# Masking transposed local-attention scores: mask products on TensorE against a minimum on VectorE

### What does this kernel compute?

```python
kidx = qpos[:, None] + offs[None, :]                 # offs = -16..16
valid = (kidx >= 1) & (kidx < s)
scores = einsum('bqhd,bqwhd->bhqw', Q * scale, Kw)
scores = where(valid, scores, -1e30)
attn = softmax(scores, axis=-1)
ctx = einsum('bhqw,bqwhd->bqhd', attn, Vw)
...
x = x + attention(xn) + experts(xn)                   # 16 experts, gates from the top 4
```

### Which lines change?

The transposed scores start on their own product; the four products of the identity with the mask table are gone. After exp, VectorE takes the minimum of each probability and a table that holds 3e38 inside the window and 0 outside it, in place, before TensorE weights the values. The table keeps one copy of each mask instead of four. `clip(u)` stands in VectorE's order behind the w2 split and ahead of the hidden split, and the weighting waits for `clipped` instead of `exp_done`.

```diff
@@ tables
-CB16, N_CB16 = spans(("identb", P), ("band_q", 3 * GH * P), ("band_k", 3 * GH * QT),
+CB16, N_CB16 = spans(("identb", P), ("band_q", 3 * GH * P), ("keep_k", 3 * QT),
...
-    band_k = np.broadcast_to(far.transpose(2, 1, 0)[:, :, None, :], (P, 3, GH, QT))
+    keep_k = np.where(band, 3e38, 0.0).transpose(2, 1, 0)
@@ VectorE
+            def clip(u):
+                n = queries(u // 2)
+                dve.wait_ge(exp_done, u + 1)
+                mine = prob[:, u % 2, 0:2 * GH * n].rearrange("p (b q) -> p b q", q=n)
+                v.tensor_tensor(mine, mine, keep_k[:, band(u // 2), 0:n].unsqueeze(1).broadcast_to([P, 2 * GH, n]), ALU.min
+                                ).then_inc(clipped, 1)
...
                 if s:
                     split_w2(s - 1)
+                if 0 <= u < UNITS0:
+                    clip(u)
+                if s:
                     for f in SPLIT_EARLY:
                         split_hidden(s - 1, f)
@@ TensorE, scores_t
-                for i in range(GH):
-                    mm(quad()[:, i, 0:2 * n].rearrange("p (a q) -> p a q", a=2), identb,
-                       band_k[:, band(tile), :].rearrange("p (h q) -> p h q", h=GH)[:, 0:2, 0:n], start=True, stop=False)
                 for a in range(2):
                     for i in range(GH):
                         ins = mm(quad()[:, i, a * n:(a + 1) * n], k_st[row_tile(i), 2 * half + a, QT * tile:QT * tile + P],
-                                 q_st[row_tile(i), 2 * half + a, QT * tile:QT * tile + n], start=False, stop=a == 1)
+                                 q_st[row_tile(i), 2 * half + a, QT * tile:QT * tile + n], start=a == 0, stop=a == 1,
+                                 skip_group_check=True)
@@ TensorE, weigh
-                pe.wait_ge(exp_done, u + 1)
+                pe.wait_ge(clipped, u + 1)
```

More of the change, by code:

```diff
@@ L119, in build @@
         band_q = cb16[:, CB16["band_q"]].rearrange("p (n c) -> p n c", n=3)
-        band_k = cb16[:, CB16["band_k"]].rearrange("p (n c) -> p n c", n=3)
+        keep_k = cb16[:, CB16["keep_k"]].rearrange("p (n c) -> p n c", n=3)
         causal_q = cb16[:, CB16["causal_q"]].rearrange("p (n c) -> p n c", n=SLOTS1)
@@ L255, in build @@
         (qk_full, v_full, v_ready, nat_ready, stackT_full, stack_act, stack_dve, s_full, nm_ready, shiftT_full, shift_ready,
-         t_full, exp_done, pv_full, norm_done, e_full, e_done, o_full, att_written, att_done, att_added, table_in) = sems(
+         t_full, exp_done, clipped, pv_full, norm_done, e_full, e_done, o_full, att_written, att_done, att_added, table_in) = sems(
             "qk_full v_full v_ready nat_ready stackT_full stack_act stack_dve s_full nm_ready shiftT_full shift_ready "
-            "t_full exp_done pv_full norm_done e_full e_done o_full att_written att_done att_added table_in")
+            "t_full exp_done clipped pv_full norm_done e_full e_done o_full att_written att_done att_added table_in")
         (yT_full, x2_ready, xn2_ready, x2T_full, x2T_done, xq_full, xq_ready, xh1_ready, xl1_ready, f_full, f_done, ffn_full, ffn_read,
@@ L1390, in constants @@
     causal_k = causal_q.transpose(3, 1, 2, 0)
-    b16 = {"identb": np.eye(P), "band_q": band_q, "band_k": band_k, "causal_q": causal_q, "causal_k": causal_k}
+    b16 = {"identb": np.eye(P), "band_q": band_q, "keep_k": keep_k, "causal_q": causal_q, "causal_k": causal_k}
     half = HD // 2
```

### Where does the old version spend its time?

How to read it: one execution, slowest core, us unless ns; L and a number is a source line. 1 busy time by engine, 2 the same in 40 slices (tenths; PEclk the granted TensorE clock), 3 DMA queues, 4 the chain that set the end, 5 groups by cost and what they waited for, 6 DMA issues and landing times.

```text
span 225.5 us, 3670 instructions; the slowest of 8 cores (219.5 to 225.5 us)
## 1 busy us (share of the span) xinstructions
PE 209.7 (93%) x1357; PEld 134.7 (60%) x1357; DVE 145.0 (64%) x361; ACT 124.0 (55%) x191; POOL 42.6 (19%) x52
## 2 busy tenths in 40 slices
PE   8579999899999889999999999999898899899993
PEld 8455776666666546666756755655477766553342
DVE  1637687376788876876776776555456986666012
ACT  2114664467976767779779688674501330064650
POOL 7020210222233222422332332242200000000000
PEclk9965999999999999999999999999999999999998
DMA  6697073111216203115312022010000000000000
GB/s 132 119 359 269 6 307 151 54 55 43 93 48 234 93 0 97 44 52 171 144 61 93 6 90 94 0 49 1 0 0 3 0 0 3 0 0 0 0 3 25
DMA packets 7206, 16.35 MB, mean 72 GB/s; under 512 B 899, under 2 KB 1924, under 8 KB 6676
## 3 DMA queue, kind: packets, MB, share of 16 engines
q1 hardware_dynamic: 6724, 15.50, 20.5%
q10 hardware_dynamic: 464, 0.61, 1.8%
HBM read 15.94 MB, written 0.16 MB: 71 GB/s over the span
## 4 chain that ended last, share of the span: by engine, by line
PE 83%; DVE 10%; issue 4%; DMA 2%
PE ps L1036 19%; PE ps L1012 7%; PE ps L1014 6%; PE ps L1013 6%; PE ps L1268 3%; PE ps L1304 3%; PE ps L1316 3%; PE ps L1103 2%; PE ps L1031 2%; PE ps L1141 2%; PE ps L1127 2%; DVE mx L896 2%; DMA x_in<-in_x 2%; PE ps L1033 2%; PE ps L1123 2%
## 5 line engine op out<-in xcount | busy, mean ns | idle before, releaser
L458 ACT ACTIVATE hid_f<-ps,cols 128x512 f32<-128x512 f32 x64 | 42.1, 677 | 33.0 <-PE ps L1014 33.0
L1036 PE MATMUL ps<-hid_f,w_f 128*128 128x512 f32 x96 | 50.3, 609 | 2.4 <-issue 2.4
L1012 PE MATMUL ps<-xh_t,w_l 128*128 128x512 f32 x64 | 39.8, 622 | 0.0
L447 ACT ACT_TABLE_LOAD x26 | 33.4, 1283 | 0.5
L393 POOL TENSOR_TENSOR w_l<-w_f,w_h 128x512 fp32r<-128x512 f32 x16 | 20.4, 1277 | 69.0 <-ACT w_h L413 69.0
L406 POOL TENSOR_TENSOR acc<-acc,prod 128x512 f32<-128x512 f32 x14 | 17.7, 1267 | 50.6 <-DVE prod L661 50.6
L1014 PE MATMUL ps<-xl_t,w_h 128*128 128x512 f32 x64 | 25.7, 402 | 0.0
L1013 PE MATMUL ps<-xh_t,w_h 128*128 128x512 f32 x64 | 25.6, 401 | 0.0
L1036 PEld LDWEIGHTS ps<-hid_f,w_f 128*128 128x128 f32 x96 | 16.7, 188 | 7.7 <-issue 4.7
L674 DVE TENSOR_TENSOR w_l<-w_f,w_h 128x128 fp32r<-128x128 f32 x16 | 20.1, 1256 | 0.5
L896 DVE TENSOR_REDUCE mx<-ps 128x1 f32<-128x512 f32 (+1 forms) x24 | 15.6, 687 | 6.6 <-PE ps L1270 6.0
(11 more groups left out here) (233 smaller groups left out, 336.4 us busy)
## 6 DMA issues: line engine op xcount, KB each, us to landing
w_f<-in_w SPq DMA_DIRECT2D x32, 256.0 KB, 2.9
gate_b<-gates_scratch SPq DMA_DIRECT2D x4, 1024.0 KB, 5.7
cb<-in_c_b SPq DMA_DIRECT2D x1, 960.0 KB, 11.7
wts<-in_wts SPq DMA_DIRECT2D x1, 672.0 KB
turns<-in_c_rope SPq DMA_DIRECT2D x1, 512.0 KB, 12.7
x_in<-in_x SPq DMA_DIRECT2D x1, 256.0 KB, 3.9
wt_loc<-in_wt_loc ACTq DMA_DIRECT2D x1, 256.0 KB, 5.1
wt_cls<-in_wt_cls SPq DMA_DIRECT2D x1, 256.0 KB, 10.3
```

The lines of the kernel that those rows point to most:

```text
L447: nc.scalar.activation(table[:, 1:2], table[:, 0:1], func).then_inc(table_in, 1)
L458: ins = nc.scalar.activation(hid_f[:, u % RING, :], bank(H_BANK + u % 2), ACT.Gelu, bias=b1[:, u:u + 1])
L1012: mm(dst, w1_l[:, s % 2, fs], xh_t[:, :], start=True, stop=False)
L1036: mm(bank(Y_BANK), w2_f[:, s % WBUF, f * P:(f + 1) * P], hid_f[:, u % RING, :], start=f == 0, stop=f == FC - 1).then_inc(chunk_done, 1)
```

### What were the times without the change?

| | |
|---|---|
| time, median of 3 (range) | 227.42 us (227.37 to 228.05) |
| profiled execution: time; span of the slowest core | 227.32 us; 225.5 us |
| spans of the 8 cores | 219.5 to 225.5 us |
| TensorE matmul busy | 209.7 us (93%), 1357 instructions |
| VectorE busy | 145.0 us (64%), 361 instructions |
| ScalarE busy | 124.0 us (55%), 191 instructions |
| GpSimd busy | 42.6 us (19%), 52 instructions |
| chain that ended last | TensorE 83%, VectorE 10%, issue 4%, DMA 2% |

### What happened to the run time?

Change in run time: -1.6%.

The changed kernel took 224.10 us (median of 4, 223.88 to 224.30) against 227.74 us before (median of 4, 227.37 to 228.27). The ratio is 0.984, with a 95% interval of 0.982 to 0.987: 3.6 us, or 1.6%, faster. 225.3 us had been forecast, with a range of 223.3 to 227.6. In the experiments two of thirteen executions of the kernel before (246.5 and 247.9 us) and one of five with the padded table (242.9 us) ran with the granted clock of one die at 0.85 to 0.86, and the medians given for these two kernels are those of the other executions.

A forecast was written before the change was run, and what follows sets the result against it. TensorE was taken to bound the expert slots: masks free 4.8 us, but VectorE after the minimum limits the gain to 11 x 0.2 = 2.2 us, 227.4 - 2.2 = 225.2; predicted 225.3 us, range 223.3 to 227.6.

The forecast's parts named there:

- the limit of the expert slots: Sixteen expert slots: TensorE sets the pace; its matmuls waited little for other engines, 1.4 us in two places for shifts.
- slots with the ternary weights: Slots in which VectorE also makes the ternary weights: gain less than 0.2 to 0.25 us, or nothing.
- The size of the mask products: Ahead of each unit's transposed scores: removing four mask products frees 0.44 us of TensorE.
- The cost of the minimum: VectorE, one per unit on 128x768: about 1.0 us, ending near 88.6, so the weighting doesn't wait for it.
- VectorE as the new limit: Normalisation: VectorE is free at 89.7, TensorE at 89.46, so a slot gains 0.2 to 0.25 us instead of 0.44.
- the mask term: Mask products over ten full units and two narrow ones: 11 x 0.44 = 4.8 us if nothing else binds.
- the part held back by VectorE: Expert slots: VectorE's chain leaves 11 x 0.2 = 2.2 us of the 4.8 us from the masks.
- The way to slower: Minimum takes 1.4 us against GpSimd, TensorE waits; 0.2 us lost in eleven slots, 229.6 us; slower by over 0.3%: 0.15.
- The prediction's zero: Constants shrinking from 960 to 744 KB: counted as nothing.

### Why was the prediction right in direction and too small in size?

**What bounds the stage.** The prediction named TensorE as the limit of the expert slots. That held in ten of the twelve slots with a unit, in which the traces show no idling of TensorE's matmuls, except the one with the minimum taken twice. The main cause of the gain is the mask products taken off TensorE: the stretch from the first to the last start of the transposed scores, eleven slots, went from 97.23 to 94.25 us (means of the eight cores, which differ by 0.1 us at most). With masks and minimum both left out, VectorE had 8.8 us of idle time ahead of the normalisations and the stretch still took 94.13 us; with masks and minimum both in it took 97.23 us. Unit 0's masks, ahead of the stretch, add another 0.34 us by the same rate.

The other two slots, of units 2 and 3, belong to VectorE, which comes late from the ternary weights. There TensorE already waited 0.44 us ahead of output 0 for VectorE's gated product, and without the masks it waited 0.79 us. The prediction had said that slots with the ternary weights would gain less or nothing, and of the masks' own time they kept nothing. They still became 0.28 and 0.36 us shorter (means of eight cores), by a path that the prediction did not have. The earlier scores let ScalarE's exp and the work behind it, and so GpSimd's subtraction, start 0.25 to 0.35 us earlier in the slot. VectorE's scaling of the weighted values, which begins while that subtraction runs and ends 0.06 us behind it, then took 0.74 us in both slots, where it had taken 1.03 and 1.20 us. So 0.6 of the 3.0 us came in this way, and here the forecast was lucky.

**The size of the mask products.** The prediction took 0.44 us a unit, the time between the start of the masks and that of the scores. This term was too large: measured against the product ahead of both, the gap fell from 0.67 to 0.33 us, so 0.34 us. With one mask of the four put back it was 0.42 us, so each mask costs about 0.085 us and 4 x 0.085 = 0.34. The other 0.10 us is the entry into the scores products, which run on 32 rows each. The Trainium skill, "TensorEngine Tiling (Array Packing)", section Key Properties, says: "Changing tiling mode (not just tile) drains the TensorE". The 0.10 us agrees in kind with that, but the scores also differ in type (float32 against bf16 masks), and no run here separates the two. Nine full units and two narrow ones (0.13 us each) make 3.3 to 3.4 us for the stretch; 3.0 us were measured. Compared slot by slot the difference goes at the shift transposes and just behind them, 0.05 to 0.10 us in each of six slots. With the minimum left out as well, 0.3 us are still missing, so the minimum accounts for 0.1 us. Of the 0.3 us, 0.13 us lie in the slot of unit 2, whose pace VectorE sets, and 0.15 us in that of unit 6, where they are not explained.

**The cost of the minimum.** About 1.0 us was forecast; it took 0.94 us, and the next instruction started 0.87 us after it. That it fits into VectorE's idle time was right. With the masks kept and the minimum added the kernel took 227.36 us against 226.94 us (ratio 1.0015, 0.9999 to 1.003), the stretch was 97.2 us as before, and VectorE's idle time ahead of the normalisations went from 11.8 to 2.4 us. The Trainium skill, "VectorE: DVE Perf Modes", section on the TRN2 errata, gives (N + 151)/0.96 ns for a float32 tensor_tensor add of N columns, by which 768 columns are an estimated 957 ns; the traces show a mean of 946 ns with one bf16 operand.

**VectorE as the new limit.** This step failed. The prediction let VectorE hold each slot to a gain of 0.2 us, 2.2 us in all, since the hidden split would free it only at 89.7 us, in the times of the trace before, while TensorE would be done at 89.46. Both ends were off and met: counted from the same product of the slot, TensorE came 0.10 us later than that and VectorE 0.16 us earlier, because the minimum took 0.94 us and began 0.07 us before the end of the subtraction ahead of it. In the trace after the change VectorE went into the normalisation at 88.59 us, with TensorE's weighting products ending at 88.52. Leaving the minimum out as well gained 0.1 us over the stretch. The full slots gained 0.24 to 0.36 us each (means of eight cores), against 0.2 us forecast. The two misses pulled opposite ways: the mask term was 1.1 us too large over the units, and the part held back by VectorE, 2.6 of 4.8 us in the prediction's sum, hardly existed. That the forecast of 225.3 us lies only 1.2 us off is in part luck.

**The way to slower.** The forecast's rival was a minimum as long as the subtraction before it, 1.4 us, against GpSimd's work on shared tiles. It did not occur, as GpSimd's addition was over when the minimum started: it took 0.94 us. Shared tiles are not what counts: that subtraction (of the w2 halves) shares none with GpSimd's addition, and it took 1.39 us in the fourteen slots in which the addition ran and 0.29 us in the two in which it did not. The mechanism itself is there. With the minimum taken twice the kernel took 237.9 us (one run), 13.8 us more, because TensorE then waited 12.4 us for VectorE, and because work of VectorE came to start while GpSimd's subtraction ran: the hidden split's subtraction took 1.64 us in place of 0.69 in two slots, and the scaling about 0.65 us in place of 0.21 in eight. The Trainium skill, "SBUF — State Buffer", in its terms, calls the port pair of VectorE and GpSimd exclusive and held for the full instruction; the traces agree for two-operand instructions of VectorE: those of 128x48 that started behind GpSimd's subtraction ended 0.06 to 0.07 us after it, however early they had started, and those that started ahead of it kept their 0.21 us.

**What did not matter.** The constants' table is 216 KB smaller; with it padded to the old size the kernel took 223.9 us, against 224.1 us. The prediction's zero for it was right.

**What stays open.** The medians differ by 3.6 us in one comparison and by about 3.1 us in the other (padded table, another set of runs), and the units account for 3.0 + 0.34 us. The difference between these is within the intervals and was not pursued. Also open are whether the 0.10 us ahead of the scores comes from the 32 rows or from the type, and where 0.15 us went that one slot lacks even without the minimum.

### What carries over to other kernels?

Price a removed matmul from the start of the product ahead of it to the start of the one behind it, in a trace with and one without, or by its neighbours of the same form: the time between the two starts next to it also holds the entry cost of what follows. Before moving work to a second engine, read the idle time just ahead of the point at which that engine next waits for the first; here 11.8 us of it took in 10.3 us of minima at a cost of 0.1 us, and a second minimum in each unit cost 13.6 us. When the slack is used up, look at which instructions of VectorE then start while GpSimd runs. And look for slots in which the engine that the change relieves already waits: there the time comes back only by the path that sets that wait.

### What did the runs show of the hardware?

- A bf16 product of 128 rows by 192 columns behind another of its kind cost 0.085 us at a granted clock of 1.00 (2.4 GHz), and the first of a 32-row float32 group came 0.10 us later than such a product would have.
- One two-operand VectorE instruction on 128x512 took 0.69 us alone and 1.64 us with a GpSimd tensor_tensor already running; a 128x48 one took 0.21 us alone and up to 1.20 us in the kernel before and 0.74 us in the changed one. What was lengthened had started second; it ended 0.06 us (128x48) or 0.55 us (128x512) after GpSimd's.
- A second minimum that waits for the first started 0.98 us after it, where an instruction without such a wait started after 0.87 us.
